# Attention with a diagonal mask added by VectorE, one transpose per chunk for the maxima, and another sum schedule in the last group

**Profile.** How to read it: one execution, slowest core, us unless ns; L and a number is a source line. 1 busy time by engine, 2 the same in 40 slices (tenths; PEclk the granted TensorE clock), 3 DMA queues, 4 the chain that set the end, 5 groups by cost and what they waited for, 6 DMA issues and landing times. The chain is left out here.

```text
span 3650.8 us, 54876 instructions
## 1 busy us (share of the span) xinstructions
PE 3551.5 (97%) x20728; PEld 2522.7 (69%) x20728; DVE 2114.3 (58%) x4033; ACT 1395.5 (38%) x2592; POOL 2113.6 (58%) x810
## 2 busy tenths in 40 slices
PE   8999999799999999999999999999985999999999
PEld 6888887555555555555555555555535999999999
DVE  4444444687777777777777777777713222222222
ACT  2111111255656656666665666666552000000000
POOL 1222221379999999999999999999991111111110
PEclk9999999799999999999999999999987999999999
DMA  4333333312202211220222022122005222222221
GB/s 148 107 102 100 102 108 91 92 36 65 65 13 65 70 46 32 65 65 13 71 65 54 24 65 64 32 52 65 19 12 157 92 70 87 74 82 79 78 83 52
DMA packets 272774, 251.87 MB, mean 69 GB/s; under 512 B 56648, under 2 KB 208712, under 8 KB 272464
## 3 DMA queue, kind: packets, MB, share of 16 engines
q1 hardware_dynamic: 264272, 248.94, 23.8%
q10 hardware_dynamic: 8320, 0.52, 0.2%
HBM read 151.88 MB, written 96.47 MB: 68 GB/s over the span
## 5 line engine op out<-in xcount | busy, mean ns | idle before, releaser
L831 POOL TENSOR_TENSOR p_probs<-p_probs 128x2048 f32<-128x2048 f32 (+3 forms) x480 | 1772.9, 3701 | 193.6 <-PE p_o L951 85.0
L1007 DVE TENSOR_REDUCE p_mx<-p_sm 128x1 f32<-128x512 f32 (+3 forms) x2240 | 1377.7, 667 | 370.4 <-PE p_sm L910 282.3
L863 ACT ACTIVATE p_probs<-p_st 128x512 f32<-128x512 f32 (+1 forms) x2240 | 1166.3, 587 | 728.9 <-PE p_st L934 303.6
L910 PE MATMUL p_sm<-p_k_st,p_q_st 96*128 96x512 f32 x1536 | 618.2, 429 | 5.1 <-DVE p_m_lo L1015 1.7
L934 PE MATMUL p_st<-p_q_st,p_k_st 98*128 98x512 f32 x1536 | 603.7, 419 | 4.7 <-ACT p_probs L863 4.6
L951 PE MATMUL p_o<-p_probs,p_v_st 128*32 128x512 f32 (+3 forms) x5120 | 578.0, 541 | 0.7 <-ACT p_probs L863 0.2
L1186 POOL TENSOR_TENSOR p_res<-p_x,p_bias 128x1024 f32<-128x1024 f32 x32 | 76.7, 2397 | 746.9 <-DMA out_dram<-p_res 699.3
L910 PEld LDWEIGHTS p_sm<-p_k_st,p_q_st 96*128 96x128 f32 x1536 | 286.1, 191 | 301.1 <-DVE p_mx L1007 193.0
L220 POOL TENSOR_TENSOR p_rot<-p_by_cos,p_by_sin 128x1280 f32<-128x1280 f32 x32 | 94.6, 2957 | 482.6 <-DVE p_by_sin L363 482.6
L934 PEld LDWEIGHTS p_st<-p_q_st,p_k_st 98*128 98x128 f32 x1536 | 288.7, 192 | 120.7 <-ACT p_probs L863 73.2
L93 PE MATMUL p_qkv<-p_w_hi,p_xt_hi 128*128 128x512 f32 x768 | 309.6, 403 | 2.5 <-DVE p_xt_lo L349 2.5
(11 more groups left out here) (125 smaller groups left out, 4143.3 us busy)
## 6 DMA issues: line engine op xcount, KB each, us to landing
p_q_st<-q_halves SPq DMA_DIRECT2D x192, 256.0 KB, 4.7
p_x<-in_L_attn_hidden_states SPq DMA_DIRECT2D x64, 512.0 KB, 4.6
q_halves<-p_f_hi SPq DMA_DIRECT2D x32, 512.0 KB, 3.3
q_halves<-p_f_lo SPq DMA_DIRECT2D x32, 512.0 KB, 4.1
o_halves<-p_o_hi SPq DMA_DIRECT2D x64, 256.0 KB, 2.1
o_halves<-p_o_lo SPq DMA_DIRECT2D x64, 256.0 KB, 2.1
p_o_hi<-o_halves SPq DMA_DIRECT2D x32, 512.0 KB, 4.2
p_o_lo<-o_halves SPq DMA_DIRECT2D x32, 512.0 KB, 5.3
```

What stands on the lines that cost most here:

```text
L831: pool.tensor_tensor(total, total, probs[:, t % NP, :, q0:BANK], ALU.add).then_inc(add_ok, 1)
L863: act.activation(out, src, ACT.Exp, scale=SM_SCALE).then_inc(p_ok, 1)
L910: mm = pe.matmul(sm[:, at, :], q_st[u][0:MROW, h0, rows], k_st[u][0:MROW, x * BANK:(x + 1) * BANK], start=True, stop=True)
L1007: dve.tensor_reduce(out, src, AX.X, ALU.max).then_inc(piece_used, 1)
```

**Old kernel.**

- time, median of 3 runs: 3651.69 us (3651.44 to 3660.47)
- the profiled execution's own time, its span: 3652.6 us, 3650.8 us
- TensorE busy: 3551.5 us (97%)
- VectorE busy: 2114.3 us (58%)
- GpSimd busy: 2113.6 us (58%)
- ScalarE busy: 1395.5 us (38%)

**Reference program.**

```python
xn = _layernorm(x, axis=-1)
q = rope((xn @ Wq.T) as 32 heads); k, v = (xn @ Wk.T, xn @ Wv.T) as 8 heads, each repeated 4 times
logits = jnp.einsum('bhqd,bhkd->bhqk', q, k) * scale
logits = jnp.where(causal[None, None], logits, jnp.finfo(logits.dtype).min)
attn = jax.nn.softmax(logits, axis=-1)
out = jnp.einsum('bhqk,bhkd->bhqd', attn, v)
x = x + out.reshape(bsz, q_len, NH * HD) @ Wo.T + ffn(xn)
```

**Change tried.**

- Where a diagonal piece holds one head (384 or 512 columns, `x == 1`), the matmul that adds the mask goes; VectorE adds a mask tile (`hidden`: zeros, then the diagonal mask in the last 128 columns) and takes the maximum in one `tensor_tensor_reduce`. Pieces of several heads keep the mask matmul.
- The maxima of a chunk's four tiles share one 128 x 128 tile and are turned by one transpose instead of four; `m_hi` and `m_lo` become 16 x 128 instead of 4 x 512. `q_st` is laid out by chunk, so that the maxima go to one contiguous row.
- In the last group the last chunk's additions on GpSimd are fewer: pairs are added below the diagonal (6 additions instead of 12, with the diagonal steps left out), and TensorE makes 10 row sums there instead of 4.
- The plan takes logits before maxima where both are equally fed, and has new costs for what changed.

```diff
-def sum_schedule():
+def sum_schedule(last):
 
     added, summed = {}, {}
     for c in range(CH):
         for j in range(0, PER * (c + 1), PER):
             t = STEPS.index((c, j))
+            if last and c == CH - 1:
+                for k in range(0, PER, 2 if j < PER * c else 1):
+                    summed.setdefault(min(NS - 1, t + k + (3 if j < PER * c else 0)), []).append(t + k)
+                    if j < PER * c:
+                        added[t + k + 1] = t + k
+                continue
             for k in range(1, PER):
                 added[t + k] = t
             summed.setdefault(min(NS - 1, t + PER + 2 + (c == CH - 1)), []).append(t)
     return added, summed
...
+class Sums:
+
+
+    def __init__(self, last):
+        self.added, summed = sum_schedule(last)
+        self.adds = sorted(self.added)
+        sums = [x for t in sorted(summed) for x in summed[t]]
+        self.events = [e for t in range(NS) for e in [("weigh", t)] + [("sum", x) for x in summed.get(t, [])]]
+        self.chunk_sums = [[x for x in sums if STEPS[x][0] == c] for c in range(CH)]
...
+USUAL, FINAL = Sums(False), Sums(True)
+NE, NA = len(USUAL.events), len(USUAL.adds)
+N_EVENTS = NE * (GROUPS - 1) + len(FINAL.events)
+
+
+def sums_of(g):
+
+    return FINAL if g == GROUPS - 1 else USUAL
...
-        return min(feed, key=fed.get) if feed else None
+        return min(feed, key=lambda k: (fed[k], k == "max")) if feed else None
...
-                end, c = self.run(kind, [("turn", 109)] * PER), use[1]
+                end, c = self.run(kind, [("turn", 109)]), use[1]
                 self.finish(("turned", g, c), end)
-                self.post("act", ("high", g, n), 590, [("turned", g, c)])
-                self.post("dve", ("bank", g, n), 670, [("high", g, n)])
+                self.post("act", ("high", g, n), 280, [("turned", g, c)])
+                self.post("dve", ("bank", g, n), 290, [("high", g, n)])
...
                 heads = 1 if use[0] == "whole" else x
-                end = self.run(kind, [full(wide)] * heads + ([full(x * P)] if use[0] == "part" else []))
+                end = self.run(kind, [full(wide)] * heads + ([full(x * P)] if use[0] == "part" and x > 1 else []))
                 self.finish(("found", g, n), end)
-                self.post("dve", ("bank", g, n), 150 + 1.045 * heads * wide + 145 * (n in LARGEST_AFTER), [("found", g, n)])
+                self.post("dve", ("bank", g, n), 150 + 60 * (use[0] == "part" and x == 1) + 1.045 * heads * wide + 145 * (n in LARGEST_AFTER), [("found", g, n)])
...
+        hidden = s.sb("hidden", [P, BANK], F32)
...
-        q_st = [s.sb(f"q_st{u}", [P, GQ, SEQ], F32R) for u in range(2)]
+        q_st = [s.sb(f"q_st{u}", [P, CH, GQ, BANK], F32R) for u in range(2)]
...
-        stage = s.sb("stage", [P, 2 * PER, P], F32)
-        m_hi = s.sb("m_hi", [GQ, 2, BANK], F32R)
-        m_lo = s.sb("m_lo", [GQ, 2, BANK], F32R)
+        stage = s.sb("stage", [P, 2, P], F32)
+        m_hi = s.sb("m_hi", [GQ * PER, 2, P], F32R)
+        m_lo = s.sb("m_lo", [GQ * PER, 2, P], F32R)
...
-                    sp.dma_start(q_st[g % 2][row:row + 1, :, cols].bitcast(F32),
+                    sp.dma_start(q_st[g % 2][row:row + 1, c].rearrange("o h q -> o (h q)").bitcast(F32),
                                  m[:, c % 2, :].bitcast(F32)).then_inc(m_in[c % 2], 16)
...
+            pool.memset(hidden[:, 0:BANK - P], 0.0).then_inc(set_ok, 1)
...
-                act.activation(m_hi[:, c % 2, :], sm[0:GQ, n % RING, :], ACT.Copy).then_inc(m_hi_ok, 1)
+                act.activation(m_hi[:, c % 2, :], sm[0:GQ * PER, n % RING, 0:P], ACT.Copy).then_inc(m_hi_ok, 1)
...
-                    for k in range(PER):
-                        slot = (PER * c + k) % (2 * PER)
-                        mm = pe.transpose(sm[:, at, k * P:(k + 1) * P], stage[:, slot, :], ident[:])
+                    mm = pe.transpose(sm[:, at, 0:P], stage[:, c % 2, :], ident[:])
...
-                rows = slice(i * P, (i + 1) * P)
+                rows = slice(i % PER * P, (i % PER + 1) * P)
+                queries = lambda h: q_st[u][0:MROW, i // PER, h, rows]
...
-                        pe.matmul(part[:, h, :], q_st[u][0:MROW, h0 + h, rows], k_st[u][0:MROW, k0:k1],
-                                  start=h == 0, stop=False, skip_group_check=True)
-                    mm = pe.matmul(part[:, :, k1 - k0 - P:k1 - k0], ident_r[:], masks[:, 0, 0:x, :],
-                                   start=False, stop=True, skip_group_check=True)
+                        mm = pe.matmul(part[:, h, :], queries(h0 + h), k_st[u][0:MROW, k0:k1],
+                                       start=h == 0, stop=x == 1, skip_group_check=True)
+                    if x > 1:
+                        mm = pe.matmul(part[:, :, k1 - k0 - P:k1 - k0], ident_r[:], masks[:, 0, 0:x, :],
+                                       start=False, stop=True, skip_group_check=True)
...
+            dve.tensor_copy(hidden[:, BANK - P:BANK], masks_f[:, 0, :]).then_inc(cast_ok, 1)
...
-                dve.tensor_reduce(stage[:, i % (2 * PER), 0:GQ], mx[:, i % PER, :, 0:slots], AX.X, ALU.max,
+                turned = stage[:, i // PER % 2, 0:GQ * PER].rearrange("p (h i) -> p h i", i=PER)
+                dve.tensor_reduce(turned[:, :, i % PER:i % PER + 1], mx[:, i % PER, :, 0:slots], AX.X, ALU.max,
                                   negate=True).then_inc(stage_ok, 1)
 
             def take(g, n):
 
                 kind, i, h, x = ORDER[n]
+                dve.wait_ge(sm_ok, N_USES * g + n + 1)
                 if kind == "whole":
-                    src, out = sm[:, n % RING, :], mx[:, i % PER, h, x:x + 1]
-                else:
-                    src = sm[:, n % RING, 0:x * (i % PER + 1) * P].rearrange("p (h k) -> p h k", h=x)
-                    out = mx[:, i % PER, h:h + x, i // PER:i // PER + 1]
-                dve.wait_ge(sm_ok, N_USES * g + n + 1)
-                dve.tensor_reduce(out, src, AX.X, ALU.max).then_inc(piece_used, 1)
+                    ins = dve.tensor_reduce(mx[:, i % PER, h, x:x + 1], sm[:, n % RING, :], AX.X, ALU.max)
+                elif x == 1:
+                    wide = (i % PER + 1) * P
+                    part = sm[:, n % RING, 0:wide]
+                    ins = dve.tensor_tensor_reduce(part, part, hidden[:, BANK - wide:BANK], 1.0, -3e38, ALU.add, ALU.max,
+                                                   mx[:, i % PER, h, i // PER:i // PER + 1])
+                else:
+                    part = sm[:, n % RING, 0:x * (i % PER + 1) * P].rearrange("p (h k) -> p h k", h=x)
+                    ins = dve.tensor_reduce(mx[:, i % PER, h:h + x, i // PER:i // PER + 1], part, AX.X, ALU.max)
+                ins.then_inc(piece_used, 1)
...
-                dve.tensor_tensor(m_lo[:, c % 2, :], sm[0:GQ, n % RING, :], m_hi[:, c % 2, :].bitcast(F32),
+                dve.tensor_tensor(m_lo[:, c % 2, :], sm[0:GQ * PER, n % RING, 0:P], m_hi[:, c % 2, :].bitcast(F32),
```

More of the change, by code:

```diff
@@ L476, in sum_schedule, with weighed, summed, left @@
     return added, summed
[L479 to L484, removed]
-LOADS = 7
[L488 to L505, removed]
+class Sums:
[5 more added lines that the diff above has]
+        self.chunk_sums = [[x for x in sums if STEPS[x][0] == c] for c in range(CH)]
+    def weighed(self, t):
+        return self.events.index(("weigh", t)) + 1
+    def summed(self, t):
+        return self.events.index(("sum", t)) + 1
+    def left(self, t):
+        taken = [self.weighed(t)]
+        if ("sum", t) in self.events:
+            taken.append(self.summed(t))
+        if t in self.added:
+            taken.append(self.summed(self.added[t]))
+        return max(taken)
+USUAL, FINAL = Sums(False), Sums(True)
[3 more added lines that the diff above has]
+    return FINAL if g == GROUPS - 1 else USUAL
+LOADS = 7
 def wait_after_start(eng, sem, value):
@@ L531, in __init__ @@
         self.at = {"max": 0, "logits": 0, "value": 0}
-        self.ends = {"max": GROUPS * N_USES, "logits": GROUPS * NB, "value": GROUPS * NE}
+        self.ends = {"max": GROUPS * N_USES, "logits": GROUPS * NB, "value": N_EVENTS}
         for c in range(CH):
@@ L596, in needs @@
             return ([("exp", *divmod(k - RING, NB))] if k >= RING else []) + ([("maxima", g, c)] if j == 0 else [])
-        g, e = divmod(self.at[kind], NE)
-        what, t = EVENTS[e]
+        g, e = self.event()
+        sums = sums_of(g)
+        what, t = sums.events[e]
         c, j = STEPS[t]
@@ L602, in needs, with event @@
             return [("exp", g, ENDS[t])] + ([("take", *chunk_before)] if j == 0 and g + c else [])
-        added = [x for x in ADDS if ADDED[x] == t]
+        added = [x for x in sums.adds if sums.added[x] == t]
         return ([("add", g, added[-1])] if added else []) + (
-            [("norm", *chunk_before)] if t == CHUNK_SUMS[c][0] and g + c else [])
+            [("norm", *chunk_before)] if t == sums.chunk_sums[c][0] and g + c else [])
+    def event(self):
```

(68 more changed lines are left out.)

**Predicted.** The prediction took TensorE to set the attention stage's pace, with GpSimd the limit after the change: about 80 us over 16 groups plus 12 us net at the end, about 90 us, giving 3,565 us, range 3,525 to 3,612.

**After the run.** Faster: a run takes 0.73% less time than it did.

The changed kernel takes 3627.45 us (median of 4 runs, 3621.95 to 3630.13) against 3651.57: a ratio of 0.9927, 95% interval 0.9907 to 0.9947, or some 24 us. The forecast was 87 us.

What follows compares the result with a forecast made beforehand.

Steps and rivals of the forecast that it cites:

- the forecast's 80 us for the 16 groups: Attention stage: masks and transposes off TensorE, cut by GpSimd's limit to about 5 us per group, 80 us over 16 groups.
- TensorE has no gap and sets the pace of the attention stage: Attention stage: TensorE busy 399.5 of 400 us, so it sets the pace; GpSimd can follow for only about 6% more.
- GpSimd becomes the limit and leaves 5 us of the 6 to 9 per group: Attention groups of 126.6 us: GpSimd needs about 118.5 us, becomes the limit and cuts the gain to about 5 us per group.
- A mask costs TensorE 0.15 to 0.25 us: Diagonal pieces in attention: each of 32 mask matmuls per group costs TensorE 0.15 to 0.25 us, 5 to 8 us per group.
- VectorE has the room for its longer instruction: Maxima of 512 pieces: VectorE can take 60 to 150 ns more on each, with no sign of waiting for GpSimd's additions.
- The new instruction holds up GpSimd and the time goes to 3,850 us: Rival: VectorE's new instruction and GpSimd hold each other up, GpSimd needs about 139 us per group, about 3,850 us; slower 0.08.
- The last group's shorter sums bring 12 us: End of last group: six fewer GpSimd additions, about 21 us, against six more TensorE row sums; 12 us net.
- Three transposes fewer per chunk bring 1 us per group: Maxima of each chunk: three transposes fewer add about 1 us to the gain per group.

**Why the forecast of 87 us was too large.**

The main cause: the forecast took the order of the work as given and priced instructions alone. The plan, given a cheaper mask, put out another order, and that order costs 39 us: with the changed kernel's instructions in the order that the plan makes for the old costs of the mask the kernel took 3588.41 us; in the order that comes with the change it takes 3627.45. That step failed, and so did the price of a mask matmul on TensorE, 0.15 to 0.25 us, which made up most of the forecast's 80 us for the 16 groups. With the order held, moving the masks to VectorE brought 24 us in one order (3612.45 to 3588.41) and 34 in the other (3661.26 to 3627.45), 0.05 to 0.07 us for each.

In the better order the whole change would have been worth 63 us (ratio 0.9825), but not by the terms of the forecast: 43 of them come with the choice of logits first (3655.69 to 3612.45, with the masks on TensorE), which the forecast left out. The runs add up to the result in this way: 4 us lost with one transpose per chunk and the shorter last sums alone, 43 gained by logits first, 24 gained by moving the masks, 39 lost by the order that the cheaper mask brings, so 24 us gained. (The runs are from two chips, on which the kernel before differs by 2 us.) If the parts add up like this, that the kernel got faster at all, as forecast, is luck: the gain that decided it was not in the forecast.

Point by point:

- *TensorE has no gap and sets the pace of the attention stage.* Held in part. GpSimd does not set the pace: with its additions cut to half (118 us of work per group down to 66) the groups were 126.9 us apart in the kernel before (126.4 with full additions) and 125.8 in the changed one, as with full additions. But TensorE was not without waits, as the waits of its weight loads in one group of the kernel before show (us in total, times, longest):

```profile
PEld p_sm L910 <- DVE p_mx L1007: 12.2, 20, 0.8
```

  These are the waits of the full pieces for VectorE's maxima alone, while the row of matmuls showed TensorE busy for 126.27 of 126.43 us.
- *GpSimd becomes the limit and leaves 5 us of the 6 to 9 per group.* Wrong for the changed kernel, whose groups stayed 125.8 us apart with half the additions. In the better order the groups took 123.3 us with GpSimd busy for 118.1; whether it limits them there was not tried. The cut to 5 us does not follow from the forecast's own numbers either: 126.6 less 118.5 us leaves room for 8.
- *A mask costs TensorE 0.15 to 0.25 us, from 0.66 us between two pieces where the columns want 0.42.* Wrong in size, three to four times too large at its middle. With the masks on TensorE and with none anywhere, in one order, the groups differ by 128.03 - 125.70 = 2.33 us, 0.07 us for each of 32 masks; on TensorE and on VectorE in the other order by 124.98 - 123.30 = 1.68 us, 0.05 us. Two matmuls of the same place in one order, with the mask and without, gave 0.10 us. The rows around the stretch that was read, in the kernel before, show why it misled:

```profile
1634.26 0.34 PE L916 MATMUL p_sm<-p_k_st,p_q_st 96*128 96x384 f32 x1
1634.44 0.22 PE L918 MATMUL p_sm<-p_masks,p_ident_r 128*128 128x128 f32 x1
1634.50 0.45 PE L934 MATMUL p_st<-p_q_st,p_k_st 98*128 98x512 f32 x1
...
1634.98 0.19 PEld L916 LDWEIGHTS p_sm<-p_k_st,p_q_st 96*128 96x128 f32 x1 [0.34 <-DVE p_mx L1007]
...
1635.33 0.47 PE L934 MATMUL p_st<-p_q_st,p_k_st 98*128 98x512 f32 x1
```

  The piece at 1634.98 us had just waited 0.34 us for VectorE to give a bank back. That wait lies ahead of the 0.66 us, but the piece after it took longer: its mask started 0.29 us behind it, where the mask of the piece at 1634.26 started 0.18 behind. The mask itself took 0.06 us in both places, from its start to the start of the next matmul (1634.44 to 1634.50, 1635.27 to 1635.33). So of the 0.24 us over the columns 0.11 belong to the start after a wait, 0.06 to the mask, and 0.07 to the logits bank behind it (0.31 us in place of 0.24, cause not shown). Over a whole group of the kernel before, the 32 masks take 0.07 us on average by this measure, which is what the runs gave.
- *VectorE has the room for its longer instruction.* This held. With no mask anywhere and a plain maximum in the same order the kernel took 3623.38 us against 3627.45, with overlapping runs, and its groups were 125.70 us against 125.75.
- *The new instruction holds up GpSimd and the time goes to 3,850 us,* the other side of the forecast: it did not happen; the additions take 4587 ns where they took 4583.
- *The last group's shorter sums bring 12 us.* Somewhat large: with the usual sums put back the kernel took 9 us more (3636.50), and the last group 121.4 us in place of 113.5.
- *Three transposes fewer per chunk bring 1 us per group.* Not shown by itself. With the masks on TensorE and maxima first the transposes and the last sums together left 3655.69 us, no gain over the kernel before; that run has another order too, so what the transposes are worth alone stays open.
- *Left out of the forecast:* that logits go first where both are equally fed. With the masks on TensorE this alone was worth 43 us (3655.69 to 3612.45), more than any other part of the change. What it is worth with the masks on VectorE was not tried.

The reading of the profile that misled: TensorE was busy for 126.27 of 126.43 us of a group in the kernel before, and that was taken for a full engine without waits, from which a mask comes off at the whole excess of one pitch (the time from one start to the next). Waits lie inside that busy time: the logits bank at 1634.50 us above shows 0.45 us busy, and the next piece starts 0.48 us behind it, where 512 columns take 0.24. The Trainium skill, "Perfetto Trace Analysis", section "Identifying the Most-Contended Engine", says that matmul busy share is not a good measure of how close a kernel is to its roofline, because matmuls are pipelined. This case agrees: with the same instructions TensorE showed 124.49 of 125.75 us in one order and 122.81 of 123.30 in the other.

What stays open: the trace shows where GpSimd waits longer in the order that the cheaper mask brings, 2.4 of the 2.45 us that a group loses by it (1.5 us at the change of groups, where more banks of maxima and logits stand ahead of the first values of the new group, and 0.9 us in the third chunk). No run moved only those banks, so that they are the reason is argued and not shown.

**What to carry to other kernels.**

Where a program lays out the order of the work from costs, a change of a cost is a change of the order: hold the order fixed to price an instruction, and hold the instructions fixed to price the order. Here moving the mask was worth 24 to 34 us and the order took back 39. To price a small matmul, read the time from its own start to the next start, over many of them: a pitch over several instructions just behind a wait also holds the slow start after that wait, which the waits of the weight loads show. And do not take a second engine at 93% for the next limit before a run has made its work shorter.

**What the runs showed of the hardware that was not expected.**

- A maximum with an addition of 512 columns from PSUM shows as two instructions on VectorE, 713 ns and an accumulator read of 141 ns that lies over the next instruction; in a row they start 0.65 us apart. VectorE's timeline of the changed kernel (start, us):

```profile
1850.59 0.14 DVE L1038 DVE_READ_ACCUMULATOR2_ANT p_mx<- 128x1 f32 x1
1850.59 0.73 DVE L1038 CUSTOM_DVE_ANT_0 p_sm<-p_sm,p_hidden 128x512 f32<-128x512 f32 x1
1851.24 0.14 DVE L1038 DVE_READ_ACCUMULATOR2_ANT p_mx<- 128x1 f32 x1
1851.24 0.73 DVE L1038 CUSTOM_DVE_ANT_0 p_sm<-p_sm,p_hidden 128x512 f32<-128x512 f32 x1
```

- With one input in PSUM and one in SBUF it ran beside GpSimd's SBUF additions with neither of them longer: 4587 ns for the largest addition (4583 before), and for itself 713 ns, as against 714 with GpSimd's additions cut to half. The Trainium skill, "SBUF — State Buffer", section "SBUF: two separate sides", names two SBUF inputs or a two-port mode as what makes VectorE and GpSimd exclude each other; the trace agrees as far as it goes, since this instruction has one SBUF input.
- Cutting GpSimd's work per group from 118.0 to 65.7 us made the groups of the kernel before 0.5 us longer, not shorter (126.43 to 126.93). In that run VectorE also copied the row sums where it otherwise takes their reciprocal. The cause is not shown.
- A matmul behind one that starts right after a wait came later than in an unbroken row. In one group of the kernel before, the mask started 0.28 to 0.29 us behind a piece of 384 columns in the three places where that piece's weight load had waited until its start, and 0.17 to 0.23 us in the other places.
